# Zero-valued products added to TensorE's stream in an eight-core two-layer attention kernel

### What does this kernel compute?

```python
# layer 0 attention, x: (2, 1024, 128), 16 heads of 8
scores = jnp.einsum('bqhd,bkhd->bhqk', q, k) * scale
scores = jnp.where(causal, -jnp.inf, scores)
out = jnp.einsum('bhqk,bkhd->bqhd', softmax(scores), v)
...
# layer 0 feed-forward: attention over the 16 heads of one token, then 8 gated experts
att = softmax(jnp.einsum('bthd,btgd->bthg', q, k) / np.sqrt(HD))
out = jnp.einsum('bthg,btgd->bthd', att, v)
combined = jnp.einsum('btd,edf,bte->btf', h2, We, gate)
...
# layer 1 attention: no mask, temperature and a cross-product term in the scores
# layer 1 feed-forward: 4 rounds of a top-2 choice among 4 experts with a hidden width of 512
```

### What was edited?

A tile STILL of 128 x 512 bf16 is set to zero by VectorE at the start. TensorE multiplies it by itself, in products of 512 columns (256 in `sum_values`), at many places of its list: with `start=True` into a bank that the next real product overwrites, or with `start=False` into bank 6 while a sum of the values is open, where they add zero. In the first attention one stands ahead of each of the 96 granules' scores; in the second, six stand ahead of each unit's first granule. The wait for the maxima of a unit (`m_in`) now comes after them, and so after the wait for ScalarE.

```diff
+        STILL = sb("STILL", [P, 512], BF16)
...
+            def idle_products(b, n, lo=0):
+                for _ in range(n):
+                    mm(PS[:, b, lo:512], STILL[:, 0:P], STILL[:, lo:512], start=True, stop=True)
...
             def turn_x(g, b):
+                if g == 1:
+                    idle_products(b, 24)
...
                 def row_maxima(x):
+                    b = bank_of(x)
                     if n == 0:
+                        if l == 0 and v == 1:
+                            idle_products(b, 12)
...
                 def scores(x):
-                    if g == 0:
-                        pe.wait_ge(s[f"m_in_{v % 2}{l}"], 32 * (v // 2 + 1))
                     if n >= 2:
                         pe.wait_ge(s[f"exp_done{l}"], n - 1)
                     at = 2 * (n % 2)
+                    if l == 1 and g == 0:
+                        idle_products(at, 6)
+                    if l == 0:
+                        idle_products(at, 1)
+                    if g == 0:
+                        pe.wait_ge(s[f"m_in_{v % 2}{l}"], 32 * (v // 2 + 1))
...
+                    open_sum[0] = l == 0 and g < len(gs) - 1          # in values()
+                def idle_beside(n):
+                    for _ in range(n if open_sum[0] else 0):
+                        mm(PS[:, 6, :], STILL[:, 0:P], STILL[:, :], start=False, stop=False)
...
                         forward[x[1]](x[2], bank_of(x)).then_inc(s[full_name], 1)
+                        idle_beside({"attended": 8, "turn_h": 4, "sum_scores": 4, "sum_values": 4}.get(x[1], 0))
...
+                # ahead of the wait of each, in group 1 of the forward steps:
+                # share 20, attended 2, turn_h 5, latent 6
             def sum_scores(p, b):
+                if p >= T // 4:
+                    idle_products(b, 6 if p == T // 4 else 12)
             def sum_values(p, b):
                 for i in range(2):
+                    if p >= T // 4:
+                        idle_products(b, 8, 256)
...
             project()
+            pe.wait_ge(s["still_set"], 1)
+            pe.wait_ge(s["v_copied0"], 1)
+            idle_products(6, 56)
...
             pe.wait_ge(s["v_copied1"], 2)
+            idle_products(6, 60)
             attention(1)
+            idle_products(0, 14)
             pe.wait_ge(s["dc_ready1"], 1)
...
             last.then_inc(s["o_psum1"], 1)
+            idle_products(0, 10)
             pe.wait_ge(s["g_normal"], 1)
...
             for x in range(R1):
+                idle_products(2, 4)
                 pe.wait_ge(s["g_cth"], x + 1)
...
+            V.memset(STILL[:, :], 0.0).then_inc(s["still_set"], 1)
```

More of the change, by code:

```diff
@@ L362, in build @@
         names = """cols_loaded x_loaded_0 x_loaded_1 first_loaded rope_loaded small_loaded later_loaded experts_loaded raw_loaded
-            values_set root_in root_out halved_set silu_exp silu_ready scb_ready dve_step pool_step mod_psum mod_final wr_ready fill_set
+            values_set root_in root_out halved_set silu_exp silu_ready scb_ready dve_step pool_step mod_psum mod_final wr_ready fill_set still_set
             fill_in_0 fill_in_1 masks_ready bd_ready rows_final wog_ready weg_ready lt_ones temp_ready
@@ L688, in attention @@
                 w = (HALF, P)[l]
+                open_sum = [False]
                 def bank_of(x):
@@ L715, in row_maxima @@
                     r = 64 * a
-                    mm(PS[:, bank_of(x), 0:wide], QT[r:r + 64, h, 2 * q + r2, P * i:P * i + P],
+                    mm(PS[:, b, 0:wide], QT[r:r + 64, h, 2 * q + r2, P * i:P * i + P],
                        KT[r:r + 64, c, 2 * q + r2, 0:wide], start=True, stop=True).then_inc(s[f"mx_full{l}"], 1)
@@ L802, in attention @@
                         forward[x[1]](x[2], bank_of(x)).then_inc(s[full_name], 1)
+                        idle_beside({"attended": 8, "turn_h": 4, "sum_scores": 4, "sum_values": 4}.get(x[1], 0))
             def share(g, b):
+                if g == 1:
+                    idle_products(b, 20)
                 if g == 0:
@@ L812, in attended @@
             def attended(g, b):
+                if g == 1:
+                    idle_products(b, 2)
                 pe.wait_ge(s["wog_ready"], 1)
@@ L820, in turn_h @@
             def turn_h(g, b):
+                if g == 1:
+                    idle_products(b, 5)
                 pe.wait_ge(s["f_hn"], g + 1)
@@ L833, in latent @@
             def latent(g, b):
+                if g == 1:
+                    idle_products(b, 6)
                 pe.wait_ge(*done("turn_h", g))
```

### What does the profiler show before the change?

One profiled execution on the slowest core, in us unless ns is written; L12 is line 12 of the kernel. 1 busy time (PEld: TensorE's weight loads), 2 busy tenths in 40 slices (PEclk: granted clock), 3 DMA queues, 4 the chain that ended last, 5 costly groups with the idle time before them and its releaser, 6 DMA issues.

```text
span 577.7 us, 7789 instructions; the slowest of 8 cores (562.3 to 577.7 us)
## 1 busy us (share of the span) xinstructions
PE 427.2 (74%) x2806; PEld 237.2 (41%) x2806; DVE 319.0 (55%) x835; ACT 212.8 (37%) x408; POOL 83.2 (14%) x173
## 2 busy tenths in 40 slices
PE   2707999978598967697957868745088886599986
PEld 2301252213132435453214458412025454499886
DVE  4807535687546775731554595361086660476666
ACT  1400435425344311336413300103026566277765
POOL 4340051000200010003042100202022331000000
PEclk9955567757655878699887779766557777578889
DMA  8945300000000000000000100314600200000000
GB/s 222 169 143 180 112 2 7 11 1 6 1 2 5 1 1 1 6 1 3 5 5 9 50 0 1 61 47 96 137 10 4 77 6 5 1 1 1 2 2 9
DMA packets 14930, 20.25 MB, mean 35 GB/s; under 512 B 4511, under 2 KB 12831, under 8 KB 13984
## 3 DMA queue, kind: packets, MB, share of 16 engines
q1 hardware_dynamic: 14892, 19.76, 13.6%
HBM read 11.82 MB, written 5.34 MB: 30 GB/s over the span
## 4 chain that ended last, share of the span: by engine, by line
PE 45%; DVE 19%; issue 13%; DMA 9%; ACT 5%; SPq 4%; POOL 3%; POOLq 0%; ACTq 0%; DVEq 0%
PE PS L792 6%; PE PS L853 6%; PE PS L716 5%; PE PS L846 3%; PE PS L759 3%; PE PS L919 2%; PE PS L915 2%; PE PS L916 2%; DMA KT<-scalar_parts 2%; DMA KT<-key_parts 2%; DVE NMA L1296 2%; DVE PROD L1383 2%; PE PS L764 2%; PE PS L876 2%; DMA QT<-NMT 2%
## 5 line engine op out<-in xcount | busy, mean ns | idle before, releaser
L1028 ACT ACTIVATE PB<-PS 128x1024 f32<-128x1024 f32 (+3 forms) x128 | 107.8, 862 | 139.7 <-PE PS L792 102.0
L716 PE MATMUL PS<-KT,QT 64*128 64x512 bf16 (+3 forms) x256 | 85.1, 444 | 66.7 <-DMA KT<-key_parts 20.9
L1296 DVE TENSOR_REDUCE NMA<-PS 128x1 f32<-128x512 f32 x96 | 62.1, 684 | 44.7 <-PE PS L716 44.5
L1293 DVE CUSTOM_DVE_ANT_0 CSV<-PS,CAUSAL 128x128 f32<-128x128 f32 (+3 forms) x128 | 57.1, 487 | 50.4 <-PE PS L716 48.1
L792 PE MATMUL PS<-PB,VA 128*32 128x128 f32 (+3 forms) x896 | 77.4, 458 | 0.3
L716 PEld LDWEIGHTS PS<-KT,QT 64*128 64x128 bf16 x256 | 19.7, 97 | 139.7 <-issue 58.4
L759 PE MATMUL PS<-QT,KT 64*128 64x512 bf16 (+3 forms) x192 | 47.3, 392 | 4.6 <-ACT PB L1028 3.2
L1159 ACT ACTIVATE HMF<-PS,COLS 128x256 f32<-128x256 f32 x64 | 31.8, 496 | 28.7 <-PE PS L919 28.5
L1517 DVE TENSOR_TENSOR HML<-HMF,HMH 128x256 fp32r<-128x256 f32 x64 | 26.1, 423 | 18.0 <-ACT HMH L1162 17.9
L853 PE MATMUL PS<-PROD,PK 128*128 128x128 f32 x256 | 33.4, 297 | 3.1 <-DVE PROD L1383 3.1
L853 PEld LDWEIGHTS PS<-PROD,PK 128*128 128x128 f32 x256 | 32.7, 212 | 4.5 <-issue 3.7
(11 more groups left out here) (245 smaller groups left out, 705.8 us busy)
## 6 DMA issues: line engine op xcount, KB each, us to landing
KT<-key_parts SPq DMA_DIRECT2D x6, 384.0 KB
CSV<-w SPq DMA_DIRECT2D x2, 1024.0 KB, 10.0
key_parts<-KP SPq DMA_DIRECT2D x4, 384.0 KB, 4.6
PK<-small SPq DMA_DIRECT2D x1, 1125.5 KB, 16.1
CSV<-rope SPq DMA_DIRECT2D x1, 1024.0 KB, 11.7
key_parts<-KP SPq DMA_DIRECT2D x4, 256.0 KB, 5.1
query_parts<-QP SPq DMA_DIRECT2D x2, 384.0 KB, 7.8
QT<-query_parts SPq DMA_DIRECT2D x2, 384.0 KB
```

The source lines that it names most:

```text
L716: mm(PS[:, bank_of(x), 0:wide], QT[r:r + 64, h, 2 * q + r2, P * i:P * i + P], KT[r:r + 64, c, 2 * q + r2, 0:wide], start=True, stop=True). ...
L1028: A(PB[:, n % 6, :, q0:512], PS[:, at:at + 2, q0:512], ACT.Exp, scale=scale).then_inc(s[f"exp_done{l}"], 1)
L1293: V.tensor_tensor_reduce(spill, PS[:, b, 0:wide], CAUSAL[:, 512 - wide:512], 1.0, LOWEST, ALU.add, ALU.max, dst)\
L1296: V.tensor_reduce(dst, PS[:, b, 0:wide], AX.X, ALU.max).then_inc(s[f"vector_read{l}"], 1)
```

### What were the times without the change?

| what | value |
|---|---|
| median of 3 runs | 574.91 us |
| the profiled execution, its own time | 579.52 us |
| the profiled execution, span of its slowest core (core 6) | 577.7 us |
| spans of the 8 cores | 562.3 to 577.7 us |
| mean granted TensorE clock, cores 0 to 3 | 0.792, 0.809, 0.789, 0.794 |
| mean granted TensorE clock, cores 4 to 7 | 0.808, 0.816, 0.737, 0.744 |
| TensorE busy | 427.2 us (74%) |
| VectorE busy | 319.0 us (55%) |
| ScalarE busy | 212.8 us (37%) |
| GpSimd busy | 83.2 us (14%) |
| chain that ended last, by engine | PE 45%, DVE 19%, issue 13%, DMA 9%, ACT 5% |

### Did it help?

Slower: a run takes 1.9% more time than it did.

| | before | changed kernel |
|---|---|---|
| median, both kernels run side by side | 575.44 us (4 runs, 574.85 to 582.66) | 586.72 us (4 runs, 584.84 to 587.63) |
| ratio to the kernel before | | 1.0186, 95% interval 1.0145 to 1.0226 |
| the profiled execution, span of its slowest core | 577.7 us | 584.2 us |
| mean granted clock of the cores, profiled execution | 0.737 to 0.816 | 0.888 to 0.918 |
| TensorE busy on core 6 | 427.2 us (74%) | 489.7 us (84%) |

A forecast was written before the change was run, and what follows sets the result against it. Both attentions were taken as bound mostly by TensorE, often at its lower clock. Gains of 8 to 12 us (first attention), some 4 (second) and 3 to 5 (other stages), about 17 together, gave 558 us, 538 to 579 8 times in 10.

The forecast's parts named there:

- That the clock rises: In both attentions, zero products filling TensorE's waits and thickening the first attention's stream would hold its clock up.
- What the clock was worth in the first attention: First attention: a third of 95 us of TensorE work, about 32 us, returns; 20 to 25 after VectorE's new waits.
- The figures behind it: First attention: mean clock 0.64, some 70% of the time at half clock; full-clock work needs about 65% of its time.
- The price of a product: 96 products ahead of granules and some 25 beside open sums, 0.21 us each at full clock: up to 25 us.
- What the waits take: First attention: existing waits take perhaps half of up to 25 us of products; VectorE hands back some gain as new waits.
- The products in the long waits cost nothing: TensorE's waits for the first keys (20.9 us) and layer 1's (20.1 us): products are free if they end before the data.
- The other stages: Second attention gives some 4 us; the stage between the attentions and the last stage 3 to 5 more.
- The way to the other side: First attention's clock stays near 0.6, each added product costs 0.43 us, kernel ends at about 595 us; slower had 0.15.
- The place of the products: Rival in the moved-products experiment: products delay scores ScalarE waits for; moving them saves at least 9 us, 570 to 577.

### Why was the prediction wrong?

The main cause of the loss is the one product of 512 columns that the change puts ahead of each of the 96 granules of the first attention. With only these taken out again, the changed kernel took 573.54 us, 0.9915 of the kernel before, instead of 1.0186 (1.0124 when it was run again); with only these added to the kernel before (and the wait for the maxima behind them), it took 595.01 us, ratio 1.0301. In the first attention, in the mean of the cores, all zero products cost TensorE 38.8 us; its own work (its busy time less the zero products) got 13.8 us shorter at the better clock, its idle time 12.1 us shorter, and 12.9 us of loss were left. The forecast was 558 us, faster; point by point:

- **That the clock rises: right.** It went from 0.79 to 0.88 in the first attention (mean of the cores), and from 0.83 (core 0 before) to 1.00 (core 3 after) in the second.
- **What the clock was worth in the first attention: wrong, and the largest miss.** The forecast was that some 95 us of TensorE's work ran at half clock, that all of it would get the full clock, and that a third of it, 32 us, would come back. Its own work got 13.8 us shorter. In the mean of the cores 77 us of its own work stood at half clock before, and 45 us still did with the change, so 32 us got the full clock and not 95. Even with two products ahead of each granule the clock was 0.91.
- **The figures behind it: misread.** They came from core 6, the slowest. The rows that the forecast used leave out the later part of the stage: from 60 to 240 us the clock of core 6 was 0.68 and not 0.64. And it was not a mix of half and full clock alone: only on cores 6 and 7, the traces before show long stretches at 0.81, neither of the two levels. The eight value products of 1.26 us, which the forecast took for full clock (65% of 1.93 us), ran in such a stretch, shown here. At full clock they take 1.07 us, 55%; this slip alone would have made the forecast return too small.

```profile
103.75:117.25 13.50, 12.41 (x84) 3.47 (x81) 10.83 (x29) 5.81 (x9) 0.00 (x0) 0.81 0.03 7
```

- **The price of a product: mis-sized.** The forecast had 0.21 us each at full clock, 25 us for all in this stage. A single one between other weights costs 0.32 us at full clock and 0.54 at half, and together they cost 38.8 us. 0.22 us is right only for one that follows another (56 in 12.25 us). There is a second price, which the forecast had at nothing: a zero product ahead of the scores ends their overlap with the product before it. With the same 96 moved to where they leave these pairs alone, the own work was 4.3 us shorter at the same clock of 0.88. By that estimate the clock gave some 18 us and the lost overlap took 4 of them back.
- **What the waits take: too little forecast.** The forecast had 12 us of the products fall into waits and 7 to 12 us come back as new waits, in net 5 us at most. Idle time fell by 12.1 us in net; the two parts can't be told apart in the traces. So against the forecast the clock's return was short by 18.2 us, the products were dearer by 13.8, and the waits helped by 7 to 12 more; together that is the way from 8 to 12 us of gain to 12.9 of loss.
- **The products in the long waits cost nothing: right in the two longest.** On core 6, TensorE's longest wait for the first keys fell from 18.2 to 4.1 us and the one for the keys of layer 1 from 20.1 to 5.4, and the data still came last. Not foreseen: twelve products stand in a wait of 2.0 to 4.2 us for the second load of keys (over the eight cores, before the change), mostly at half clock, and take 4.3 to 5.3 us there. The time to the first exponential grew by 2.5 us in one pair of profiles; in the run again by 1.9. That those twelve are all of it was not tried alone.
- **The other stages: right in direction and nearly in size.** 7 to 9 us were forecast; the second attention gave 2.8, the stage between 1.7 and the rest 1.7, in all 6.2.
- **The way to the other side** was a clock that stays near 0.6, at about 595 us. The loss came by another way: the clock rose, and still returned less than the products cost.

Core 3 of the changed kernel over the second attention, after core 0 of the kernel before, shows a stage where the products do pay. There they stand in its waits for the maxima: in the mean of the cores 9.8 us of products came in, idle time fell by 5.5 us and own work by 7.1.

```profile
421.80:479.30 57.50, 44.73 (x798) 27.49 (x797) 31.61 (x56) 38.09 (x53) 16.53 (x42) 0.83 0.07 23
```

```profile
438.90:493.60 54.70, 47.80 (x840) 26.77 (x836) 30.79 (x53) 37.08 (x53) 15.45 (x37) 1.00 0.07 24
```

The place of the products was a rival: one ahead of the scores delays what ScalarE waits for. With the 96 moved ahead of the value products the kernel took 582.82 us, beside 586.06 for the changed kernel. The place and the smaller price together are worth 3.2 us, by the medians and in the stage, and not the loss. What stays open is why the stage gave back only 3.2 of the 10.6 us that TensorE was spared in that run; on core 0 its waits for VectorE, GpSimd and ScalarE grew, each by 0.6 to 2.5 us, and no single one stands out. The maxima's wait, moved behind ScalarE's, was not tried alone; it stayed in place in the kernel at 0.9915, so it is not the cause of the loss.

### What carries over to other kernels?

Put a product that is there for the clock into a wait. In the stream it has to earn its price, here 0.32 us between other weights: compare the price of all of them with the own work that runs at half clock, on the mean of all the cores and not on the slowest, and let the clock rise only as far as an experiment shows. Look too at what overlapped at the place where it goes. The split by parts, own work, added work, idle time and clock, tells which of the terms was off. The mean clock alone does not tell the time: the kernel at 586.72 us had the better one.

### What did the runs show of the hardware that was not expected?

- A product of 512 columns costs 0.32 us between products with other weights, 0.22 us behind one with the same, at full clock; at half clock 0.54 us. One of 128 columns costs 0.16 and 0.22 us.
- A busy TensorE was not always at the full clock. Before the change, core 6 was busy for 9.78 of 10 us from 160 to 170 us and for 10.00 of 10 in the next ten, at a clock of 0.50 in both. Core 0 was busy for 10.00 of 10 us from 160 to 170 us at 0.50 too, while core 5, with the same kinds of products in the same stretch, was busy for 9.67 at 0.91. What makes the difference stays open. First the two rows of core 6, then the one of core 5:

```profile
160.00:170.00 10.00, 9.78 (x31) 3.24 (x30) 3.92 (x13) 3.43 (x7) 0.00 (x0) 0.50 0.01 2
170.00:180.00 10.00, 10.00 (x31) 3.98 (x31) 3.12 (x7) 4.43 (x6) 0.00 (x0) 0.50 0.00 1
```

```profile
160.00:170.00 10.00, 9.67 (x60) 3.99 (x60) 4.37 (x13) 6.30 (x9) 0.00 (x0) 0.91 0.01 2
```

- With the same number of zero products, 512 columns each gave a clock of 0.88 and 128 columns 0.81 in the first attention, where no such product at all (but the rest of the change) gave 0.83.
- A zero product over the full height of the array, put between two products that use half of its rows each, ends their overlap: without it they start 0.01 us apart.
- In one execution, two of eight cores (6 and 7) had stretches at a granted clock of 0.81, while the other two of their die had only 0.50 and 1.00.
